# Dummy matmuls in a layer norm: 144 in one block, or 8 behind each of eight chunks

## What was changed

The block of 144 dummy matmuls is taken out of `emit_ln`. In its place 8 dummy matmuls, of the same shape and into the same PSUM, are emitted for each of the 8 chunks: 64 in each of the two layer norms, 128 instead of 288 in all. The first of each 8 waits for its chunk's multiply (`va`). The last of the 64 increments the semaphore that the barrier waits for.

```diff
                     cb2 = P.emit("vector",
                             lambda e: e.tensor_copy(B2SB[:], PB2[:]),
                             waits=[("SV", cb1)], inc="SV")
-                    kw_last = 0
-                    for kwi in range(144):
-                        kw_last = P.emit("tensor",
-                                lambda e, kwi=kwi: e.matmul(
-                                    PB1[:, (kwi % 4) * 512:(kwi % 4) * 512 + 512],
-                                    ONES[0:1, 0:128], ONES[0:1, 0:512],
-                                    start=True, stop=True),
-                                waits=([("SV", cb2)] if kwi == 0 else []),
-                                inc=("ST" if kwi == 143 else None))
                     applied = []
                     prev = cb2
                     for c in range(NCH):
...
                         applied.append(prev)
+                        for kwi in range(8):
+                            P.emit("tensor",
+                                   lambda e, kwi=kwi: e.matmul(
+                                       PB1[:, (kwi % 4) * 512:(kwi % 4) * 512 + 512],
+                                       ONES[0:1, 0:128], ONES[0:1, 0:512],
+                                       start=True, stop=True),
+                                   waits=([("SV", va)] if kwi == 0 else []),
+                                   inc=("ST" if (kwi == 7 and c == NCH - 1)
+                                        else None))
                     return applied
```

## The computation

```python
# x: (8, 2048, 1024); layer 0, pre-norm
x = x + _L0_attn_ref(_layernorm(x), Wqkv, bqkv, Wr, br)     # 16 heads of 64
x = x + _L0_ffn_ref(_layernorm(x), router_w, ..., rw2, rb2)  # shared FFN + 8 experts, top 2
def _layernorm(x, axis=-1, eps=1e-5):
    m = jnp.mean(x, axis=axis, keepdims=True)
    v = jnp.var(x, axis=axis, keepdims=True)
    return (x - m) / jnp.sqrt(v + eps)
```

## The kernel as it stood

| | |
|---|---|
| time, median of 2 runs | 4017.98 us (3913.47 and 4122.48) |
| the profiled execution's own time | 3889.77 us |
| its span, slowest core | 3888.2 us |
| spans of the 8 cores | 3867.6 to 3888.2 us |
| TensorE busy | 3021.0 us (78%) |
| line 247, dummy matmuls | x288, 123.2 us busy |
| line 756, first expert matmul | x4608, 1033.6 us busy |
| line 843, second expert matmul | x4608, 999.0 us busy |
| line 257, multiply of the normalization, in one layer norm | x8, 18.3 us busy |
| line 261, subtract of the normalization, in one layer norm | x8, 9.8 us busy |

### Profiler output for the unedited kernel

How to read it: one execution, slowest core, us unless ns; L and a number is a source line. 1 busy time by engine, 2 the same in 40 slices (tenths; PEclk the granted TensorE clock), 3 DMA queues, 4 the chain that set the end, 5 groups by cost and what they waited for, 6 DMA issues and landing times.

```text
span 3888.2 us, 44927 instructions; the slowest of 8 cores (3867.6 to 3888.2 us)
## 1 busy us (share of the span) xinstructions
PE 3021.0 (78%) x15668; PEld 1405.7 (36%) x15668; DVE 1164.3 (30%) x2358; ACT 840.3 (22%) x1354; POOL 28.8 (1%) x55
## 2 busy tenths in 40 slices
PE   4654554555554445877999999999999999999997
PEld 1222222222222223322444444444444444444443
DVE  5122222222222222251132333333333333333332
ACT  0133233232232232001212121121212112122210
POOL 0000000000000000000000000000000000000000
PEclk7555555555555555866999999999999999999998
DMA  2100000000000000050022220502222050221302
GB/s 88 28 1 1 1 1 1 1 1 1 1 1 1 1 1 1 1 87 1 1 44 44 40 48 1 87 1 44 44 39 50 1 87 1 44 44 33 55 1 87
DMA packets 7083, 98.22 MB, mean 25 GB/s; under 512 B 1860, under 2 KB 2260, under 8 KB 2388
## 3 DMA queue, kind: packets, MB, share of 16 engines
q0 software_dynamic: 3984, 77.81, 11.9%
q1 hardware_dynamic: 2884, 17.53, 1.3%
HBM read 164.58 MB, written 8.39 MB: 44 GB/s over the span
## 4 chain that ended last, share of the span: by engine, by line
PE 74%; DVE 11%; issue 7%; ACT 6%; DMA 1%; DVEq 1%; SPq 0%; ACTq 0%; POOL 0%
PE PM L756 27%; PE PM L843 26%; PE PS L450 6%; DVE SMASK L430 5%; PE PS L411 4%; PE PB L247 3%; ACT PTA L435 2%; ACT PTB L435 2%; DVE AVN L467 2%; PE PTR L474 2%; PE PS L353 2%; ACT PTB L421 2%; PE PS L517 2%; DVE RZ L462 1%; PE PS L379 1%
## 5 line engine op out<-in xcount | busy, mean ns | idle before, releaser
L756 PE MATMUL PM<-XLN,W 128*128 128x512 bf16 x4608 | 1033.6, 388 | 15.2 <-DVE WB L901 14.4
L843 PE MATMUL PM<-H1G,W 128*128 128x512 bf16 x4608 | 999.0, 379 | 0.0
L773 ACT ACTIVATE H1G<-PM,B1C 128x512 bf16<-128x512 f32 x576 | 395.9, 687 | 1591.9 <-PE PM L756 1591.9
L756 PEld LDWEIGHTS PM<-XLN,W 128*128 128x128 bf16 x4608 | 458.3, 100 | 587.4 <-issue 107.0
L843 PEld LDWEIGHTS PM<-H1G,W 128*128 128x128 bf16 x4608 | 451.0, 98 | 543.6
L822 DVE TENSOR_TENSOR H1G<-H1G,WB 128x512 bf16<-128x512 bf16 x512 | 217.6, 425 | 694.1 <-ACT H1G L773 694.1
L858 DVE TENSOR_TENSOR XRES<-XRES,PM 128x512 f32<-128x512 f32 x288 | 197.9, 687 | 652.8 <-PE PM L843 652.8
L474 PE MATMUL PTR<-IDB,AVN 128*64 128x128 bf16 x256 | 68.0, 266 | 320.4 <-DVE AVN L467 320.4
L430 DVE TENSOR_TENSOR SMASK<-PS,MASKS 128x512 f32<-128x512 f32 x256 | 176.9, 691 | 375.8 <-ACT PTB L421 137.0
L411 PE MATMUL PS<-QT,KT 64*128 64x512 bf16 x640 | 284.4, 628 | 0.0
L450 PE MATMUL PS<-VA,PTB 128*128 128x65 bf16 x1536 | 97.6, 243 | 190.3 <-ACT PTB L435 190.3
(11 more groups left out here) (105 smaller groups left out, 1216.5 us busy)
## 6 DMA issues: line engine op xcount, KB each, us to landing
W<-w1cat POOLq DMA_DIRECT2D x9, 4096.0 KB, 28.5
W<-w2cat POOLq DMA_DIRECT2D x9, 4096.0 KB, 28.5
XRES<-xt SPq DMA_DIRECT2D x8, 1024.0 KB
ot<-XRES SPq DMA_DIRECT2D x8, 1024.0 KB
WRF<-wr_rl POOLq DMA_DIRECT2D x1, 2048.0 KB, 17.2
MASKS<-c_masks SPq DMA_DIRECT2D x1, 512.0 KB
B1C<-b1col POOLq DMA_DIRECT2D x9, 8.0 KB, 27.7
B2C<-b2col_t POOLq DMA_DIRECT2D x9, 4.0 KB, 3.5
```

The source lines that it names most:

```text
L756: lambda e, psv=psv, kc=kc, ht=ht, tt=tt: e.matmul(psv, W1[:, kc * DFF + ht * 128: kc * DFF + (ht + 1) * 128], xln(kc)[:, tt * 512:(tt + 1 ...
L773: lambda e, h1sl=h1sl, psv=psv, e_i=e_i, ht=ht: e.activation(h1sl, psv, AF.Gelu, bias=B1C[:, (e_i % 2) * 16 + ht: (e_i % 2) * 16 + ht + 1]),
L843: lambda e, psv=psv, kc=kc, dtl=dtl, buf=buf: e.matmul(psv, W2[:, kc * D + dtl * 128: kc * D + (dtl + 1) * 128], H1G[:, buf * 8192 + kc * 512:
```

## Measured

New time over old: 0.9849, so faster.

| | before | with the change |
|---|---|---|
| median of all timed runs | 3902.38 us (10 runs) | 3832.72 us (12 runs) |
| fastest run | 3889.92 us | 3830.88 us |
| profiled execution's own time | 3889.77 us | 3830.94 us |
| span, slowest core | 3888.2 us (core 1) | 3829.4 us (core 2) |

The ratio of the times is 0.9849, 95% interval 0.9819 to 0.9878: 1.5% faster, clear of noise. Some runs in this document, up to 4286 us, were disturbed by a lower clock on one die; every ratio and every comparison of single runs leaves them out, the medians do not.

The account below looks back on a forecast made before the run. The dummy matmuls were taken to bound both layer norms; 29.7 us less in each summed to -59.4 us from 3889.8 us, with the profiled execution near 3830 us, the timed median near 3850 us, range 3800 to 3960 us.

Parts of the forecast that it names:

- What bounds the stage: Both layer norms: the chain of waits runs through all 144 dummy matmuls, 61.6 us each time; VectorE needs about 29.8 us.
- The size: Each layer norm: last batch ends near 31.9 us instead of 61.6, so 29.7 us less; -59.4 us in all, 1.5%.
- Eight fit into one chunk: Layer norm batches: eight dummies take 3.42 us, less than the 3.73 us between VectorE's chunks, so no batch delays the next.
- Nothing takes it back: Behind both layer norms: what follows starts on TensorE or at the barrier, so the whole -59.4 us stays.
- The clock, the strongest way to the other side: Attention, 1,400 us: clock 0.50 instead of 0.55, TensorE half some 9% longer, 65 us; ends near 3895 us; no separate chance.
- The term that was off: Whole kernel: timed median expected near 3850 us, against a profiled execution near 3830 us.

## Review

### Why the prediction was right

The main cause: in each layer norm the barrier or the router waited for a block of 144 dummy matmuls that took TensorE 61.6 us, while VectorE needed 29.8 us for the work that matters. With 64 dummies in batches TensorE ends 2.4 us behind VectorE's last subtract (106.6 and 104.2 us). Cutting the old block from 144 to 64, with nothing interleaved, took the kernel from 3872.8 to 3807.1 us (ratio 0.9831); putting all 144 behind the chunks, 18 to each, gave 3877.5 us (ratio 1.0026). So the count is the cause. The interleaving adds nothing to the gain: the same 64 in one block were 2.45 us quicker in layer norm 1 and 4.57 us in layer norm 2 than 8 behind each chunk.

- **What bounds the stage.** The prediction read it off the chain of waits, which ran through the whole block twice, and not off TensorE's busy share, where 123.2 of 3,021 us look small. Right: both stages shrank and the others stayed.
- **The size.** Forecast was a last batch ending 31.9 us after the first multiply starts, so -29.7 us in each layer norm and -59.4 us in all. Measured: the batch ended 32.1 us after it (103.02 + 3.58 - 74.51), both stages lost 29.56 us, and the profiled execution went from 3889.77 to 3830.94 us, -58.8 us. The forecast for that execution was "near 3830 us". By the median core of each die the gain was 59.5 and 60.7 us, so the fit does not hang on which core was the slowest.
- **Eight fit into one chunk.** Eight dummies, 3.42 us by the forecast, were held against 3.73 us between chunks. Measured: TensorE sat idle 0.16 us before each batch but the first, which it has to wait for. This is where the sum could have broken: with 18 to a chunk TensorE does not wait again and both stages are 2.4 us longer than before the change.
- **Nothing takes it back.** What follows starts behind TensorE or the barrier, so it moved forward whole. On the slowest core attention as a stage took 1.9 us more, 1.0 of them in the load behind the barrier (17.6 instead of 16.6 us), and experts and router gave 1.8 us; over all eight cores the medians of attention are 1560.0 and 1560.3 us, so nothing was taken back beyond the spread of the cores.
- **The clock, the strongest way to the other side.** Had pauses between batches put attention at 0.50 instead of 0.55, the time would have ended near 3895 us. It did not happen: 0.54 against 0.55 over 1,445 us, with TensorE busy 742.7 against 743.0 us. With no dummies at all it is 0.54 too, and with dummies that do raise the clock to 1.00 it is again 0.54. In these runs attention's clock does not hang on what the dummies leave.
- **The term that was off.** The timed median was forecast at 3850 us, 20 us above the profiled execution, with an eye to the two timed runs then known, 3913.47 and 4122.48 us. It was 3832.72 us, within 2 us of the profiled one. The range, 3800 to 3960 us, left 127 us above that and 33 us below: those two runs said little of the median of many.

The Trainium skill, TensorE: Matmul & The Clock Gate, in the passage on the measured gap of 56 ns, gives 426.7 ns from start to start for matmuls of 512 columns at the lower level. The trace agrees: 61.6 us / 144 = 0.428 us.

### What to carry to other kernels

Work that nobody reads still has an end that a barrier or the next instruction in its queue waits for: look for it in the chain of waits, and size it against the engine it is meant to run beside, here 3.4 us of dummies to 3.7 us of real work. Before keeping filler matmuls, look at the granted clock beside them and behind them, and try the kernel without them. Here one-row dummies left it at 0.50; dummies over 128 rows raised it to 1.00, attention behind them was at 0.54 all the same, and with them the two stages were still 0.8 and 1.6 us longer than with none. No dummies at all brought the first expert matmul forward by another 4.8 us (the slowest core of either trace, on two chips; 5.3 us by the medians over the cores).

### What the runs showed of the hardware

One-row matmuls did not raise the clock. The 144 of the kernel before ran back to back for 61.6 us with the granted clock at 0.50, the lower level, from beginning to end. Windows of TensorE alone in the kernel before (length, busy, granted clock, DMA share, GB/s):

```profile
74.00:136.00 62.00, 61.59 (x144) 0.50 0.00 1
1697.00:1759.00 62.00, 61.70 (x145) 0.50 0.19 33
```

The changed kernel's 64 matmuls, made to run over 128 rows in the same places and with longer pauses between batches (1.84 us against 0.16), went in layer norm 1 from 3.57 us for the first eight to 1.89 us for the third; in layer norm 2 the clock read 0.90 over the normalization and 1.00 behind its end. The Trainium skill, TensorE: Matmul & The Clock Gate, in Part 1 on the clock gate, says the gate is set "based on how busy the PE has been recently". Taken as busy time alone, this case does not agree: 99% busy with one-row matmuls stayed at the lower level, about half busy (16.08 of 30 us) with 128-row ones reached the upper. Dummies with a number of rows in between were not tried.
